# Attention scores handed from TensorE to ScalarE by one PSUM bank instead of two

### What does this kernel compute?

```python
scores = jnp.einsum('bhqd,bhkd->bhqk', q / math.sqrt(HEAD_DIM), k)
scores = scores + attention_bias
scores = jnp.where(src_mask, -jnp.inf, scores.astype(jnp.float32))
probs = jax.nn.softmax(scores, axis=-1).astype(v.dtype)
ctx = jnp.einsum('bhqk,bhkd->bhqd', probs, v)
```

### Which lines change?

A transfer unit is now one chunk, not one half: `turn` issues four transposes into one bank, and `exp_chunk` is one exponential of 128x512. There are 16 such units in a step instead of 8 (`NH`). The lists `PE_STEP` and `ACT_STEP` are written anew for that unit: "Tjc" and "Ejc" now name chunk c. `context` waits for the last exponential of its own chunk, and signals after every chunk. GpSimd's staging of the values, ScalarE's copy of the context and VectorE's waits count in the new unit. What is computed stays the same.

```diff
-PE_STEP = "s C0 s T00 s s C1 s C2 s s C3 T01 s T10 s s T11 s s T20 F s s T21 T30 s s T31".split()
-ACT_STEP = "h1 h2 E00 F E01 E10 h3 E11 E20 E21 E30 h4 E31".split()
+PE_STEP = ("s C0 s T00 s C1 T01 s C2 T02 s C3 T03 s T10 s T11 s T12 T13 s s T20 T21 F s T22 s T23 T30 s T31 s "
+           "T32 s T33 s").split()
+ACT_STEP = "h1 h2 E00 E01 F E02 E03 E10 E11 h3 E12 E13 E20 E21 E22 E23 E30 E31 h4 E32 E33".split()
...
-NH = 2 * G
+NH = QT * G
...
-                    pool.wait_ge(ctx_ready, step * 2)
+                    pool.wait_ge(ctx_ready, step * QT)
...
-            def exp_half(l, i, j, half, first):
-                act.wait_ge(turned_ready, (i + NI * l) * NH + TURNS.index((j, half)) + 1)
+            def exp_chunk(l, i, j, c, first):
+                act.wait_ge(turned_ready, (i + NI * l) * NH + TURNS.index((j, c)) + 1)
                 if j == 0 and not first:
-                    act.wait_ge(ctx_ready, (i + NI * l) * 2 + (half - 1))
-                nc.scalar.activation(probs[:, j, 2 * half:2 * half + 2, :], turned[:, 2 * half:2 * half + 2, :],
-                                     ACT.Exp).then_inc(probs_ready, 1)
+                    act.wait_ge(ctx_ready, (i + NI * l) * QT - QT + c + 1)
+                nc.scalar.activation(probs[:, j, c, :], turned[:, c, :], ACT.Exp).then_inc(probs_ready, 1)
...
-            def turn(l, i, j, half):
+            def turn(l, i, j, c):
...
-                same = [n for n in TURNS if n[1] == half]
-                at = same.index((j, half))
+                same = [n for n in TURNS if n[1] == c]
+                at = same.index((j, c))
                 if not (isinstance(i, int) and i == 0 and at == 0):
                     pe.wait_ge(probs_ready, (i + NI * l) * NH + EXPS.index(same[at - 1]) + 1 - (0 if at else NH))
-                for c in range(2 * half, 2 * half + 2):
-                    for t in range(QT):
-                        mm = nc.tensor.transpose(turned[:, c, t * P:(t + 1) * P],
-                                                 shifted[:, j, t, c * P:(c + 1) * P], ident)
+                for t in range(QT):
+                    mm = nc.tensor.transpose(turned[:, c, t * P:(t + 1) * P], shifted[:, j, t, c * P:(c + 1) * P], ident)
                 mm.then_inc(turned_ready, 1)
...
-                if c % 2 == 0:
-                    pe.wait_ge(probs_ready, step * NH + last_of_half(EXPS, c // 2))
+                pe.wait_ge(probs_ready, step * NH + last_of_chunk(EXPS, c))
...
-                if c % 2 == 1:
-                    mm.then_inc(ctx_ready, 1)
+                mm.then_inc(ctx_ready, 1)
```

More of the change, by code:

```diff
@@ L212, in build, with last_of_chunk @@
         AHEAD = 2
-        def last_of_half(order, half):
-            return max(n + 1 for n, (_, h) in enumerate(order) if h == half)
+        def last_of_chunk(order, chunk):
+            return max(n + 1 for n, (_, c) in enumerate(order) if c == chunk)
         HEAD_GROUPS = ((0, G + AHEAD), (G + AHEAD, H), (H, B * H))
@@ L513, in shift @@
                                          bias=minus_max[:, j, t:t + 1]).then_inc(shift_act, 1)
-            def exp_half(l, i, j, half, first):
-                act.wait_ge(turned_ready, (i + NI * l) * NH + TURNS.index((j, half)) + 1)
+            def exp_chunk(l, i, j, c, first):
+                act.wait_ge(turned_ready, (i + NI * l) * NH + TURNS.index((j, c)) + 1)
                 if j == 0 and not first:
-                    act.wait_ge(ctx_ready, (i + NI * l) * 2 + (half - 1))
-                nc.scalar.activation(probs[:, j, 2 * half:2 * half + 2, :], turned[:, 2 * half:2 * half + 2, :],
-                                     ACT.Exp).then_inc(probs_ready, 1)
+                    act.wait_ge(ctx_ready, (i + NI * l) * QT - QT + c + 1)
+                nc.scalar.activation(probs[:, j, c, :], turned[:, c, :], ACT.Exp).then_inc(probs_ready, 1)
             def copy_ctx(l, i):
                 step = i + NI * l
-                act.wait_ge(ctx_ready, (step + 1) * 2)
+                act.wait_ge(ctx_ready, (step + 1) * QT)
                 if not (isinstance(step, int) and step == 0):
@@ L545, in attention_step @@
                     elif what[0] == "E":
-                        exp_half(l, i, int(what[1]), int(what[2]), first)
+                        exp_chunk(l, i, int(what[1]), int(what[2]), first)
                     elif not first:
@@ L680, in scores @@
                 nc.tensor.matmul(bank, q_tile, k_tile, start=not general, stop=True).then_inc(scores_ready, 1)
-            def turn(l, i, j, half):
+            def turn(l, i, j, c):
                 head = (i + NI * l) * G + j
-                if half == 0:
+                if c == 0:
                     pe.wait_ge(shift_pool, head + 1)
@@ L1039, in maxima @@
                 if not (isinstance(i, int) and i == 0):
-                    dve.wait_ge(turned_ready, step * NH - NH + max(TURNS.index((j, half)) + 1 for half in range(2)))
+                    dve.wait_ge(turned_ready, step * NH - NH + max(TURNS.index((j, c)) + 1 for c in range(QT)))
                 for t in range(QT):
```

### Where does the old version spend its time?

One profiled execution on the slowest core, in us unless ns is written; L12 is line 12 of the kernel. 1 busy time (PEld: TensorE's weight loads), 2 busy tenths in 40 slices (PEclk: granted clock), 3 DMA queues, 4 the chain that ended last, 5 costly groups with the idle time before them and its releaser, 6 DMA issues.

```text
span 450.4 us, 7719 instructions
## 1 busy us (share of the span) xinstructions
PE 393.8 (87%) x2242; PEld 223.2 (50%) x2242; DVE 273.5 (61%) x1057; ACT 255.2 (57%) x337; POOL 87.3 (19%) x104
## 2 busy tenths in 40 slices
PE   2794899939999999998999957799499999999887
PEld 1552376535765665543345632555276556555332
DVE  2483977837878886144314637778278888872342
ACT  1532488836978898413112222888457889887220
POOL 1320322302223232010001102223022322330000
PEclk9685689968999999989996755999879999999989
DMA  7848998997897987100000189988987788610001
GB/s 250 314 164 239 250 327 275 185 327 267 296 360 253 369 294 247 40 0 1 0 0 1 41 256 217 355 282 214 272 306 272 265 278 279 238 42 1 1 1 47
DMA packets 56149, 88.13 MB, mean 196 GB/s; under 512 B 3306, under 2 KB 22072, under 8 KB 56124
## 3 DMA queue, kind: packets, MB, share of 16 engines
q1 hardware_dynamic: 55972, 87.28, 60.2%
q10 hardware_dynamic: 152, 0.52, 0.3%
HBM read 80.90 MB, written 6.82 MB: 195 GB/s over the span
## 4 chain that ended last, share of the span: by engine, by line
PE 60%; issue 13%; DMA 11%; DVE 7%; ACT 5%; SPq 3%; DVEq 0%; POOL 0%
PE turned L696 18%; PE ctx_acc L711 10%; PE score L680 9%; DMA bias<-in_bias_dram 6%; PE turned L823 6%; PE score L620 3%; SPq L325 3%; PE ctx_acc L837 2%; PE score L837 2%; PE turned L822 2%; ACT probs L520 2%; PE turned L652 2%; DMA vec<-in_vec_dram 1%; DVE row_max L1045 1%; DMA scratch_k<-probs 1%
## 5 line engine op out<-in xcount | busy, mean ns | idle before, releaser
L1045 DVE CUSTOM_DVE_ANT_0 shifted<-score,bias 128x512 f32<-128x512 f32 x256 | 166.7, 686 | 31.5 <-issue 30.8
L520 ACT ACTIVATE probs<-turned 128x1024 f32<-128x1024 f32 x128 | 127.7, 1021 | 32.3 <-PE turned L696 31.3
L696 PE MATMUL turned<-const,shifted 128*128 128x128 f32 x1024 | 139.0, 283 | 3.9 <-ACT probs L520 3.4
L696 PEld LDWEIGHTS turned<-const,shifted 128*128 128x128 f32 x1024 | 121.3, 146 | 31.3 <-ACT probs L520 19.2
L680 PE MATMUL score<-k_stack,q_stack 73*128 (+1 forms) x256 | 91.9, 413 | 31.7 <-DVE row_max L1045 16.9
L431 POOL TENSOR_TENSOR shifted<-shifted,row_max 128x512 f32<-128x512 f32 x64 | 66.6, 1040 | 224.4 <-DVE row_max L1045 224.4
L512 ACT ACTIVATE shifted<-shifted,minus_max 128x512 f32<-128x512 f32 x128 | 85.2, 717 | 42.5 <-DVE minus_max L1048 42.5
L680 PEld LDWEIGHTS score<-k_stack,q_stack 73*128 (+1 forms) x256 | 24.5, 101 | 86.6 <-issue 67.5
L711 PE MATMUL ctx_acc<-probs,v_step 128*32 128x512 f32 x512 | 67.4, 604 | 0.0
L1044 DVE MEMSET pace<- 128x1 f32 x256 | 15.1, 59 | 32.7 <-DMA bias<-in_bias_dram 14.5
L1050 DVE TENSOR_SCALAR shifted<-shifted,row_max 128x512 f32<-128x512 f32 x64 | 30.7, 480 | 0.0
(11 more groups left out here) (125 smaller groups left out, 289.0 us busy)
## 6 DMA issues: line engine op xcount, KB each, us to landing
bias<-in_bias_dram SPq DMA_DIRECT2D x64, 1024.0 KB, 6.0
scratch_q<-probs SPq DMA_DIRECT2D x12, 384.0 KB, 2.9
q_stack<-scratch_q SPq DMA_DIRECT2D x6, 384.0 KB
k_stack<-scratch_k SPq DMA_DIRECT2D x6, 384.0 KB
scratch_k<-probs SPq DMA_DIRECT2D x12, 128.0 KB, 3.0
q_stack<-scratch_q SPq DMA_DIRECT2D x6, 240.0 KB
k_stack<-scratch_k SPq DMA_DIRECT2D x6, 240.0 KB
w<-in_L_cond_W_dram SPq DMA_DIRECT2D x4, 256.0 KB, 5.9
```

Of the source, the lines that this page charges most:

```text
L520: nc.scalar.activation(probs[:, j, 2 * half:2 * half + 2, :], turned[:, 2 * half:2 * half + 2, :], ACT.Exp).then_inc(probs_ready, 1)
L696: mm = nc.tensor.transpose(turned[:, c, t * P:(t + 1) * P], shifted[:, j, t, c * P:(c + 1) * P], ident)
L1045: nc.vector.tensor_tensor_reduce(shifted[:, j, t, :], score[:, BANK[j * QT + t], :], bias[:, j, t, :], 1.0, LOWEST, ALU.add, ALU.max, row_ ...
```

### What were the times without the change?

| | before |
|---|---|
| median of 3 runs | 449.51 us (447.67 to 452.65) |
| span of the profiled execution | 450.4 us |
| TensorE matmul busy | 393.8 us (87%) |
| VectorE busy | 273.5 us (61%) |
| ScalarE busy | 255.2 us (57%) |
| GpSimd busy | 87.3 us (19%) |
| mean granted TensorE clock | 0.894 |
| bias loads | 64 of 1 MB |

### What was expected?

TensorE was taken to bound the full-rate steps at about 15.4 us. Of 1.2 us of waits, 0.7 saved less 0.5 given back: 0.2 us x 11 steps = 2 us faster, 448 us, range 437 to 459.

### Faster or slower?

Slower: a run takes 1.1% more time than it did.

| | before | after |
|---|---|---|
| median | 448.94 us (4 runs) | 455.72 us (4 runs, 452.59 to 457.42) |
| ratio after / before | | 1.0114, 95% interval 1.0067 to 1.0161 |
| span of the profiled execution | 450.4 us | 454.3 us |
| TensorE matmul busy | 393.8 us | 392.0 us |
| ScalarE busy | 255.2 us | 259.1 us |

The kernel became slower by 1.1%. Seven of the 19 runs of the kernel before that stand beside the first four experiments are more than 1.5% above its fastest: they count in the ratios given there, and without such runs on either side these four ratios are 0.997 (0.994 to 1.001), 1.025, 1.014 and 1.006, in the order of the experiments.

What follows compares the result with a forecast made beforehand.

Steps and rivals of the forecast that it cites:

- 0.5 us given back by a fuller ScalarE: Per step, ScalarE at 14.8 us of 15.4 has 0.6 us of slack, and gives back 0.5 us of the saving.
- TensorE's work stays the same: TensorE, each step: its work is unchanged by the finer unit; no cost was set for it.
- TensorE is busy throughout at the full granted clock: Full-rate steps, about 11 of 16: TensorE always busy, 116 matmul instructions taking about 15.4 us a step.
- the 19.2 us, 1.2 us a step, can shrink: Transposes' weight loads waiting for exponentials: banks come free sooner, so 0.7 of 1.2 us a step is saved.
- 1.0 us more: ScalarE, each step: sixteen exponentials at an estimated 0.55 us make 8.8 us, raising its work from 13.7 to 14.8 us.
- The way to the other side: Exponentials keep 598 ns, ScalarE needs 15.6 us plus waits, full-rate steps 16.4 us, kernel 460 us; slower by over 1%: 0.29.
- nothing of the change counts where the bias loads set the pace: Steps paced by bias loads (DMA share 0.98) take 20 us, and the change has no effect there.

Runs made afterwards that it cites:

- the first four experiments: Grain alone, TensorE's order put back (0.9934); order alone, two-bank transfers (1.0218); changed kernel, later tiles early (1.0107); changed kernel, first eight tiles early (1.0051); ratios to before.

### Why was the prediction wrong?

The forecast was 448 us, a gain of 2 us, with TensorE the limit, 1.2 us of waits a step of which the finer grain was to save 0.7, and 0.5 us given back by a fuller ScalarE. Measured were a loss of 1.1% (448.94 to 455.72 us, ratio 1.0067 to 1.0161).

- **The main cause, and the first failed step: the new order of TensorE puts the score tiles too late.** The steady step of four heads grew from 15.60 to 16.80 us. At the end of each step TensorE loses 0.64 us waiting for VectorE's first maximum of the next head, which frees a score bank, and then 0.44 us for the second; between these two waits there is no transpose to do any more. The kernel before loses 0.21 us at that place, so the two waits make 0.87 us of the 1.20; the rest is in small losses inside the step, 0.1 us of it a wait for an exponential. With the changed transfers but TensorE's order as it was before, the step was 15.60 us again and the kernel no slower than before (449.49 us against 452.92 beside it). With the old transfers of two banks and the score tiles placed late, the step was 16.6 us and the kernel 461.95 us (1.0218 of before, 1.0129 to 1.0307). The prediction said that "TensorE's work stays the same" and put the new order of that work at nothing, without looking at the place of the score tiles. The diff showed it: the twelfth of sixteen tiles went from behind the second head's transposes to behind three quarters of the third head's, and the last from before the final transposes to behind them.
- **That TensorE is busy throughout at the full granted clock: right**, and stronger than it was used. The chain of waits over a steady step of the kernel before was TensorE's own work but for 0.3%. The step, taken as 15.4 us, is 15.60.
- **The second failed step: "the 19.2 us, 1.2 us a step, can shrink", of which 0.7 us were to be saved.** The 19.2 us are the waits of the transposes' weight loads for exponentials. They are not idle times of TensorE: in a steady step of the kernel before, the weight loads are busy for 9.5 of 15.6 us and the matmuls for all 15.6. If TensorE's chain has no gap, nothing is to be had. With the finer grain alone the steady step was 15.60 us, the same to 0.01 us, with the chain TensorE's own again but for 0.4%; saved: 0, and given back to a fuller ScalarE: 0. Both statements were in one prediction and excluded each other. The Trainium skill, in "Perfetto Trace Analysis", section Optimizing Scalar/DVE Operations, says that breaking instructions up may finish work sooner where an unsaturated ScalarE or VectorE makes others wait. Here the grain did so only at a layer's end: 12.86 instead of 13.87 us for its last step.
- **"1.0 us more" of ScalarE work a step: wrong in size.** The estimate took 0.55 us for an exponential of 128x512. Eight in a row took 3.98 us after the change, 0.50 us each, so sixteen are 8.0 us against 8 x 0.965 = 7.7 us before: 0.2 to 0.3 us, off the critical path. The timeline of ScalarE after the change:

```profile
378.73 3.98 ACT L522 ACTIVATE probs<-turned 128x512 f32<-128x512 f32 x8
...
389.37 1.34 ACT L514 ACTIVATE shifted<-shifted,minus_max 128x512 f32<-128x512 f32 x2 [2.51 <-DVE minus_max L1045]
```

  In the same step ScalarE stood idle for 2.5 us for VectorE, so it had room. The same section of "Perfetto Trace Analysis" in the Trainium skill gives ScalarE a fixed cost of about 51 ns for an operation that reads PSUM. The trace agrees within its rounding: from the second one on, an exponential of 128x512 takes (3.98 - 0.61) / 7 = 0.48 us and one of 128x1024 1.93 - 1.02 = 0.91 us, so cutting one in two costs 2 x 0.48 - 0.91 = 0.05 us.
- **The way to the other side: right in direction, wrong in cause.** It had ScalarE grow past TensorE, at 460 us. ScalarE's busy time rose by only 3.9 us in the whole kernel, 255.2 to 259.1.
- **That nothing of the change counts where the bias loads set the pace: about right.** In the one long step of a layer VectorE waits for a bias load (in the first layer 7.1 us before and 5.9 us after, in the second 7.4 and 6.4), and that step took 23.4 instead of 25.4 us. So it hid part of the loss: five other steps of the second layer lost 5.7 us, the layer lost 2.7 us. But it is one step of a layer and takes 25.4 us; none of the steps measured took the 20 us that the prediction gave to about 5 of the 16.

**What stays open.** That the order of TensorE's work is the cause, and not the size of the transfers, is shown by the two kernels that change one of them alone. That it is the late score tiles within that order is read from the two waits, and what each part costs from counting in the traces. With the last group of transposes put between the two waiting tiles and the last eight tiles moved a little forward, the second wait shrank from 0.44 to 0.10 us, the step from 16.80 to 16.40 us and the kernel by 1.7% (451.36 against 459.13 us beside it). No run removed the first wait with the early part of the new order kept. Moving the later tiles forward in pairs and threes brought the loss at the step's end back to what it was before the change but made TensorE lose 0.7 us for a score bank at the third tile in a row, and the step was 16.56 us. Moving the first eight tiles forward and leaving the last late gave 16.93 us. So no run shows what the early part of the new order costs alone; the trace has small losses there, some 0.06 us at each of two contexts.

### What carries over to other kernels?

When a change alters both the size of a transfer and the order of an engine's work, write down, for each producer of the order, how much work stands between it and the point that needs it, before and after: the score tiles feed VectorE, and VectorE frees the banks for later score tiles. Ask the chain of waits of one steady step first; if it is one engine's work without gaps, idle times elsewhere are no source of gain, and any new order can only keep the step or lengthen it. When tiles share three buffers, keep other work between the tiles that are likely to wait: here transposes put between the two waiting tiles cut the second wait from 0.44 to 0.10 us, while the first, whose tile was moved forward without a filler, stayed. And count a loss by the starts of the matmuls, less what the kernel before loses at the same place: by the starts of the weight loads (1.30 us from 382.26 to 383.56, where 0.55 is usual) the two waits would be 0.75 + 0.44 = 1.19 us and would seem to explain the whole step, and they explain 0.87.

### What did the runs show of the hardware?

- VectorE loses about half a microsecond between the last instruction of a loop's pass and the first of the next. After the normalisation at 381.89 us (0.29 us long) its first instruction of the next pass starts at 382.68, with 0.50 us of idle time, though the score tile it reads had been started at 380.94. The profile names a score tile as the releaser. The same 0.50 us is in the kernel before, in the one with the finer transfers alone and in the one with transposes between the last two tiles; in the first layer it is 0.47 us. At the step written out behind the loop the two instructions follow at once (398.69 plus 0.29, then 399.06). That it is the loop's branch is an inference. It is in both kernels, so it isn't the difference; but after the change it lies on the path to the two waits.

```profile
382.68 0.06 DVE L1041 MEMSET pace<- 128x1 f32 x1 [0.50 <-PE score L681]
...
399.06 0.69 DVE L1042 CUSTOM_DVE_ANT_0 shifted<-score,bias 128x512 f32<-128x512 f32 x1
```

- The granted clock was 1.00, the upper of its two levels (2.4 GHz), in the steady steps of both kernels, so none of the 1.20 us is the clock's.
